# Weighted rows formed directly from turned P tiles, with a new order of the first loads and of the last graph's ends

**Profile.** The page is one execution under the profiler, slowest core; times in us unless marked ns, Lnnn a source line. Parts: engine busy times, 40 slices in busy tenths (PEclk is TensorE's granted clock), DMA queues, the critical chain, the costliest instruction groups (busy, mean ns, idle before and its releaser), DMA issues.

```text
span 152.5 us, 2880 instructions
## 1 busy us (share of the span) xinstructions
PE 144.2 (95%) x682; PEld 97.4 (64%) x682; DVE 132.4 (87%) x458; ACT 138.4 (91%) x297; POOL 91.9 (60%) x156
## 2 busy tenths in 40 slices
PE   5998999999999999999999999999999999999960
PEld 4745557485766758485857667584857667584950
DVE  5479799979999999989999999989999999899691
ACT  3679999999999999999999999999999999999750
POOL 2100062924959597795949596885949498577073
PEclk9999999999999999999999999999999999999997
DMA  5999999999698949597988959494970102202205
GB/s 137 260 368 157 302 203 269 357 363 258 187 264 289 245 148 285 111 336 106 338 132 279 207 186 265 142 301 101 346 110 21 48 0 73 69 0 71 69 0 148
DMA packets 52913, 28.79 MB, mean 189 GB/s; under 512 B 28313, under 2 KB 44702, under 8 KB 52894
## 3 DMA queue, kind: packets, MB, share of 16 engines
q1 hardware_dynamic: 52864, 28.58, 72.0%
q10 hardware_dynamic: 30, 0.01, 0.0%
HBM read 24.38 MB, written 4.19 MB: 187 GB/s over the span
## 4 chain that ended last, share of the span: by engine, by line
PE 86%; DVE 4%; ACT 3%; DMA 2%; issue 1%; POOL 1%; ACTq 0%
PE oT_ps L498 34%; PE pT_ps L490 17%; PE ring L481 9%; PE ring L482 8%; PE ring L483 8%; PE o_ps L507 4%; PE ring L477 3%; DMA a_rows<-in_L_gnn_a_rel_dram 2%; ACT p_sb L643 1%; DVE y_sb L913 1%; ACT near_sb L636 1%; DVE y_sb L886 1%; PE xT_ps L459 1%; ACT pT_sb L651 1%; POOL y_sb L426 1%
## 5 line engine op out<-in xcount | busy, mean ns | idle before, releaser
L498 PE MATMUL oT_ps<-pT_sb,x_sb 128*128 128x512 f32 x120 | 54.0, 593 | 0.0
L643 ACT ACTIVATE p_sb<-e_sb,low_all 128x512 f32<-128x512 f32 x64 | 46.9, 736 | 0.4 <-DVE low_all L856 0.3
L845 DVE SCALAR_TENSOR_TENSOR near_sb<-adj_sb,ring 128x512 f32<-128x512 int32 x56 | 37.7, 678 | 9.5 <-issue 6.1
L856 DVE CUSTOM_DVE_ANT_0 e_sb<-ring,near_sb 128x512 f32<-128x512 f32 x63 | 42.6, 679 | 0.2
L651 ACT COPY pT_sb<-pT_ps 128x512 f32<-128x512 f32 x64 | 36.1, 591 | 3.1 <-PE pT_ps L490 2.5
L490 PEld LDWEIGHTS pT_ps<-ident,p_sb 128*128 128x128 f32 x256 | 30.3, 141 | 13.0 <-issue 7.9
L636 ACT ACTIVATE ring<-ring,c_lift 128x512 f32<-128x512 f32 x56 | 37.3, 674 | 0.3 <-DVE near_sb L845 0.3
L498 PEld LDWEIGHTS oT_ps<-pT_sb,x_sb 128*128 128x128 f32 x120 | 22.6, 189 | 23.5 <-issue 21.6
L490 PE MATMUL pT_ps<-ident,p_sb 128*128 128x128 f32 x256 | 36.2, 273 | 1.0 <-ACT p_sb L643 0.8
L481 PE MATMUL ring<-halves 128*128 128x512 f32 x56 | 26.7, 478 | 0.0
L399 POOL TENSOR_SCALAR y_sb<-y_sb,neg_mean,rstd 128x128 f32<-128x128 f32 x56 | 24.3, 446 | 1.6
(11 more groups left out here) (109 smaller groups left out, 142.7 us busy)
## 6 DMA issues: line engine op xcount, KB each, us to landing
adj_sb<-in_adj_dram SPq DMA_DIRECT2D x15, 1024.0 KB, 5.7
x_sb<-in_x_dram SPq DMA_DIRECT2D x16, 256.0 KB, 5.4
out_dram<-y_sb SPq DMA_DIRECT2D x15, 256.0 KB, 3.2
x_blk<-in_x_dram SPq DMA_DIRECT2D x52, 64.0 KB, 5.4
adj_sb<-in_adj_dram SPq DMA_DIRECT2D x4, 256.0 KB, 5.8
out_dram<-y_sb SPq DMA_DIRECT2D x2, 128.0 KB, 2.1
w_rows<-in_L_gnn_time_w_dram ACTq DMA_DIRECT2D x1, 1.2 KB
a_rows<-in_L_gnn_a_rel_dram ACTq DMA_DIRECT2D x1, 2.5 KB
```

Source lines behind the costliest of these rows:

```text
L498: last = nc.tensor.matmul(oT_ps[:], x_sb[b % XBUF][:, c, :], pT_sb[b % 2][:, c, :, :], start=(c == 0), stop=(c == NT - 1))
L643: nc.scalar.activation(p_sb[k][:, t, :, :].rearrange("p c q -> p (c q)"), e_sb[k][:, t, :], ACT.Exp, bias=low_all[:, at:at + 1], scale=-1. ...
L845: nc.vector.scalar_tensor_tensor(near, adj_sb[b % ADJBUF][:, t, :], -1.0, term, ALU.add, ALU.add).then_inc(adj_added, 1)
L856: nc.vector.tensor_tensor_reduce(out=e_sb[k][:, t, :], in0=score_bank(b, t), in1=near_sb[at % NEARBUF][:], scale=-SLOPE * BIG, scalar=3.0e ...
```

**Starting point.**

- median time of 3: 154.59 us (154.58 to 155.76)
- the profiled execution: 154.33 us, span 152.5 us
- TensorE (PE) busy: 144.2 us, 95% of the span, 682 instructions
- ScalarE (ACT) busy: 138.4 us, 91%
- VectorE (DVE) busy: 132.4 us, 87%
- GpSimd (POOL) busy: 91.9 us, 60%
- chain that ended last: PE 86%, DVE 4%, ACT 3%, DMA 2%
- granted TensorE clock: 0.994 of full

**Computes.**

```python
# x (16, 512, 128) f32, adj (16, 512, 512) int32, 0 or 1 in the drawn inputs
e_struct = einsum('bid,bjd,rd->bijr', hidden, hidden, a_rel)       # hidden = x
e_time   = einsum('bijt,rt->bijr', cos(adj[..., None] * time_w), t_rel)
e        = leaky_relu(e_struct + e_time, 0.2)
sel      = take_along_axis(e, clip(adj - 1, 0, 4)[..., None], -1)[..., 0]
alpha    = softmax(where((adj >= 1) & (adj <= 5), sel, -9e15), -1)
out      = layernorm(x + einsum('bij,bjd->bid', alpha, hidden))
```

**Change tried.** It drops oT_sb, oT_ps and `turn_back`: `weigh(b, t)` now forms rows of tile t directly for all graphs, with the turned P blocks and x as `last_weigh` had them, into one of two o_ps banks. It puts weigh(b, 0) between the third and fourth transpose, and the others at the graph's end; ScalarE's and VectorE's orders are changed along with it. At the start the first x comes in two loads, with a_rel between them, and both are issued by SyncE; the first tile of adj is loaded ahead of the second x, and the filler matmuls are fewer and shorter. On GpSimd the variance of a graph and the `rest` of another come ahead of the root (not in the cut below). In the last graph the third row block is normalized by VectorE instead of GpSimd, and the store of the graph before it is issued by ScalarE instead of SyncE.

```diff
-    WARM_UP = 4
+    WARM_UP = 3
...
-        oT_ps = bank("oT_ps", [P, NT, P])
-        o_ps = bank("o_ps", [P, NT, P])
+        o_ps = [bank(f"o_ps{k}", [P, NT, P]) for k in range(2)]
...
+            load_first_x(0)
+            sp.dma_start(a_rows[:], a_rel).then_inc(a_in, 16)
+            load_first_x(1)
+            load_first_adj(0)
             load_x(1)
-            load_first_adj(0)
             load_first_adj(1)
             load_first_adj(2)
+            load_first_adj(3)
             load_x(2)
-            load_first_adj(3)
             load_adj(1)
...
-                sp.wait_ge(last_y_ready, hi // 2 + 1)
-                if lo == 2:
-                    sp.wait_ge(third_y_ready, 1)
+                sp.wait_ge(last_y_ready, hi)
...
-            k, ky = LAST % 2, LAST % YBUF
-            pool.wait_ge(rstd_ready, LAST + 2)
-            nc.gpsimd.tensor_scalar(y_sb[ky][:, 2, :], y_sb[ky][:, 2, :], mean_var[k][:, 2, 0:1], rstd[k][:, 2:3],
-                                    ALU.subtract, ALU.mult).then_inc(third_y_ready, 1)
...
+            def first_transpose_x(n):
+                pe.wait_ge(first_x_in[n], 16)
+                for t in (2 * n, 2 * n + 1):
                     last = nc.tensor.transpose(first_xT(t), x_sb[0][:, t, :], ident[:])
                 last.then_inc(xT_done, 1)
-                for t in (2, 3):
-                    last = nc.tensor.transpose(first_xT(t), x_sb[0][:, t, :], ident[:])
-                last.then_inc(xT_done, 1)
+
+            def short_blanks(count):
+                for n in range(count):
+                    last = nc.tensor.matmul(pT_ps[1][:, 0, 0:P // 2], blank[:], blank[:, 0:P // 2], start=True, stop=True)
+                last.then_inc(warm, 1)
...
-            def weigh(b):
-                pe.wait_ge(pT_ready, NT * b + NT)
-                if b >= 1:
-                    pe.wait_ge(oT_ready, b)
+            def weigh(b, t):
+                if b >= 3 and t == 0:
+                    pe.wait_ge(x_in[b % XBUF], 16 * (b // XBUF) + (0 if b % XBUF == 0 else 16))
+                pe.wait_ge(pT_ready, NT * b + t + 1)
+                if t == 0 and b == 0:
+                    pe.wait_ge(c_ready, 2)
+                elif t == 0 and b >= 2:
+                    pe.wait_ge(y_added, NT * (b - 1))
+                to = last_o(t) if b == LAST else o_ps[b % 2][:, t, :]
                 for c in range(NT):
-                    last = nc.tensor.matmul(oT_ps[:], x_sb[b % XBUF][:, c, :], pT_sb[b % 2][:, c, :, :],
-                                            start=(c == 0), stop=(c == NT - 1))
-                last.then_inc(oT_done, 1)
-
-            def turn_back(b):
-                pe.wait_ge(oT_ready, b + 1)
-                if b >= 1:
-                    pe.wait_ge(y_added, NT * b)
-                for t in range(NT):
-                    last = nc.tensor.transpose(o_ps[:, t, :], oT_sb[b % 2][:, t, :], ident[:])
-                last.then_inc(o_done, 1)
-
-            def last_weigh(t):
-                b = LAST
-                pe.wait_ge(pT_ready, NT * b + t + 1)
-                for c in range(NT):
-                    last = nc.tensor.matmul(last_o(t), pT_sb[b % 2][:, c, t, :], x_sb[b % XBUF][:, c, :],
+                    last = nc.tensor.matmul(to, pT_sb[b % 2][:, c, t, :], x_sb[b % XBUF][:, c, :],
                                             start=(c == 0), stop=(c == NT - 1))
                 last.then_inc(o_done, 1)
...
+            short_blanks(1)
             pe.wait_ge(ident_ready, 1)
+            first_transpose_x(0)
             pe.wait_ge(a_in, 16)
-            nc.tensor.transpose(o_ps[:, 0, 0:R], a_rows[:], ident[0:R, 0:R]).then_inc(a_done, 1)
-            nc.tensor.matmul(pT_ps[1][:, 0, :], blank[:], blank[:], start=True, stop=True).then_inc(warm, 1)
-            first_transpose_x()
-            for n in range(2):
-                last = nc.tensor.matmul(pT_ps[1][:, 0, :], blank[:], blank[:], start=True, stop=True)
-            last.then_inc(warm, 1)
+            nc.tensor.transpose(o_ps[0][:, 0, 0:R], a_rows[:], ident[0:R, 0:R]).then_inc(a_done, 1)
+            short_blanks(2)
+            first_transpose_x(1)
+            short_blanks(2)
             score(0, 0)
             pe.wait_ge(c_step, 3)
-            nc.tensor.transpose(o_ps[:, 1, 0:R], c_wide[:], ident[0:R, 0:R]).then_inc(c_done, 1)
+            nc.tensor.transpose(o_ps[0][:, 1, 0:R], c_wide[:], ident[0:R, 0:R]).then_inc(c_done, 1)
+            score(0, 1)
             transpose_x(1)
-            score(0, 1)
             score(0, 2)
             score(0, 3)
-            for b in range(LAST):
+            transpose_p(0, 0)
+            score(1, 0)
+            transpose_x(2)
+            transpose_p(0, 1)
+            score(1, 1)
+            transpose_p(0, 2)
+            weigh(0, 0)
+            transpose_p(0, 3)
+            score(1, 2)
+            score(1, 3)
+            weigh(0, 1)
+            weigh(0, 2)
+            weigh(0, 3)
+            for b in range(1, LAST):
                 transpose_p(b, 0)
                 score(b + 1, 0)
-                if b == 0:
-                    transpose_x(2)
-                else:
-                    turn_back(b - 1)
                 transpose_p(b, 1)
                 score(b + 1, 1)
                 transpose_p(b, 2)
-                if b == 0:
-                    score(1, 2)
+                weigh(b, 0)
                 transpose_p(b, 3)
-                if b >= 1:
-                    score(b + 1, 2)
+                score(b + 1, 2)
                 score(b + 1, 3)
-                weigh(b)
+                weigh(b, 1)
+                weigh(b, 2)
+                weigh(b, 3)
             transpose_p(LAST, 0)
             transpose_p(LAST, 1)
-            turn_back(LAST - 1)
-            last_weigh(0)
+            weigh(LAST, 0)
             transpose_p(LAST, 2)
-            last_weigh(1)
+            weigh(LAST, 1)
             transpose_p(LAST, 3)
-            last_weigh(2)
-            last_weigh(3)
+            weigh(LAST, 2)
+            weigh(LAST, 3)
 
...
-                    act.wait_ge(oT_done, b - 1)
+                    act.wait_ge(o_done, NT * (b - 2) + t + 1)
                 nc.scalar.copy(pT_sb[b % 2][:, :, t, :], pT_ps[t % 2][:]).then_inc(pT_ready, 1)
-
-            def copy_oT(b):
-                act.wait_ge(oT_done, b + 1)
-                if b >= 2:
-                    act.wait_ge(o_done, b - 1)
-                nc.scalar.copy(oT_sb[b % 2][:], oT_ps[:]).then_inc(oT_ready, 1)
...
             for b in range(2, LAST):
                 copy_pT(b, 0)
                 exponents(b, 3)
                 copy_pT(b, 1)
                 lift(b + 1, 0)
                 copy_pT(b, 2)
+                lift(b + 1, 1)
                 copy_pT(b, 3)
-                lift(b + 1, 1)
                 exponents(b + 1, 0)
-                lift(b + 1, 2)
                 if b + 3 < B:
                     high(b + 3)
+                lift(b + 1, 2)
                 lift(b + 1, 3)
                 exponents(b + 1, 1)
                 exponents(b + 1, 2)
-                copy_oT(b)
             copy_pT(LAST, 0)
             copy_pT(LAST, 1)
             exponents(LAST, 3)
             copy_pT(LAST, 2)
             copy_pT(LAST, 3)
             late_normal(LAST - 1)
+            act.wait_ge(late_y_ready, NT)
+            act.dma_start(out_v[LAST - 1], y_sb[(LAST - 1) % YBUF][:]).then_inc(stored[(LAST - 1) % YBUF], 16)
...
-            add_adj(2, 0)
-            invert_sums(1)
-            residual(0, 0, 1)
-            row_stats(0, 0, 1)
-            residual(0, 1, 3)
-            row_stats(0, 1, 2)
-            add_up(2, 0)
-            turn_x(4)
-            add_adj(2, 1)
-            add_adj(2, 2)
-            add_adj(2, 3)
-            row_stats(0, 2, 3)
-            residual(0, 3, 4)
-            add_up(2, 1)
-            add_up(2, 2)
-            row_stats(0, 3, 4)
-            add_up(2, 3)
-            moments(0)
-            for b in range(2, LAST - 1):
+            turn_x(3)
+            for b in range(1, LAST):
+                if b >= 2 and b + 3 < B:
+                    turn_x(b + 3)
+                residual(b - 1, 0, 2)
                 add_adj(b + 1, 0)
-                residual(b - 1, 0, 1)
-                invert_sums(b)
-                residual(b - 1, 1, 3)
+                residual(b - 1, 2, 3)
                 add_adj(b + 1, 1)
                 add_up(b + 1, 0)
+                if b == 1:
+                    turn_x(4)
+                row_stats(b - 1, 0, 1)
+                residual(b - 1, 3, 4)
+                add_up(b + 1, 1)
+                row_stats(b - 1, 1, 2)
                 add_adj(b + 1, 2)
-                if b + 3 < B:
-                    turn_x(b + 3)
+                row_stats(b - 1, 2, 3)
                 add_adj(b + 1, 3)
-                row_stats(b - 1, 0, 1)
-                add_up(b + 1, 1)
-                residual(b - 1, 3, 4)
+                row_stats(b - 1, 3, 4)
                 add_up(b + 1, 2)
```

(188 more changed lines are left out.)

1 line of the change is left out of this document (removed).

**Outcome.** The edit saved 3.3% of the run time.

The changed kernel takes 149.84 us (median of 4, 149.32 to 150.59) against 154.86 (median of 4, 154.58 to 155.76): a ratio of 0.967, with a 95% interval of 0.961 to 0.973. The profiled execution took 149.93 us, with a span of 148.0.

What follows compares the result with a forecast made beforehand. The prediction took TensorE to bound every stage. Gains of 5.0 us over 14 periods, 0.8 and 0.2 at the end, 0.4 at the start and 0.2 in the ramp sum to 6.6, so 148.0; it predicted 148.2, range 146.3 to 150.8.

Steps and rivals of the forecast that it cites:

- The step from TensorE's work to its period: Steady graphs: TensorE's period falls from 8.49 to about 8.1 us, taken as 8.13 with some cross waits.
- the gains at the start and at the end: Start: about 0.4 us from x's first half and shorter fillers; end: about 0.8 from VectorE's wait, about 0.2 from third last row.
- the two terms of TensorE's work: Per graph on TensorE: turning back removed (0.44 us); four direct rows take 3.5 to 3.6 against 3.43.
- its worst case: Weight loads don't hide, rows take 1.1 us, TensorE waits for score banks: period 8.9, end about 160.5; slower chance 0.03.
- The size of a period's gain: Steady graphs: 0.36 us for each of 14 periods, 5.0 us in all.
- 0.2 for the ramp: Ramp at the start: it loses its turning back as well, perhaps 0.2 us.
- its own terms: Whole kernel: the gains sum to 6.6 us, so 148.0, while 148.2 was predicted.

**Why the prediction was right, and where its steps failed.**

The prediction was 148.2 us, 146.3 to 150.8, faster by over 1%; 149.84 was measured. Direction and range held. The step from TensorE's work to its period failed, and the gains at the start and at the end were mis-sized.

- **The cause.** It said that TensorE bounds every stage, so that dropping the turning back (0.44 us a graph) and paying 0.1 to 0.2 more for direct rows (a graph's rows formed straight from the turned P tiles) makes the period 8.1 us. The period is 8.09, and the two terms of TensorE's work were right: without the turning back, and 3.57 for four row blocks (0.89 for one, where the last graph had shown 0.87 to 0.90). But the step from the work to the period failed. With direct rows alone the period was 8.55 us and the kernel took 156.11, slower than before by 0.6%. The kernel before was held at 8.49 by a ring, a loop of waits through two engines, just above TensorE's 8.41 of work: the graph's products, a transpose and a score, VectorE's work up to the release of the first of three score banks, and the score of the fourth tile that needs that bank. Removing the turning back shortens TensorE's work and not the ring; direct rows make the ring longer. The main cause of the gain is the pair: direct rows, and the product of the first row block moved ahead of the third and fourth score, which takes 0.89 us out of the ring. These two alone gave 149.82 us, with a period of 8.11. The prediction read 8.4 of 8.49 us as work and left the rest unasked, which was the ring's excess; it named waiting for score banks only in its worst case. That the change held the piece which opens the ring was luck for the forecast, as the prediction gave the new places of the products no part in it.
- **VectorE's new order.** It shortens the ring too. With the product put back to the graph's end and the rest of the change kept, the period was 8.19 us: the ring was still the longer bound, but by 0.1 only. What the moved product is worth in the time of the whole change stays open, as the four executions of that kernel ran from 151.69 to 156.51 us.
- **The size of a period's gain.** 0.36 us for 14 graphs, 5.0 in all, was forecast. From graph 1 to graph 15 it was 6.2 us: 0.40 a graph in the steady part, and more at its two ends, where the kernel before had been slower (8.88 from graph 1 to graph 2, 8.09 after).
- **ScalarE.** It was to come to 7.8 us of work a period and not to become the limit. It did (7.88 busy in 8.09), and it has little room left: with one extra copy a graph the period rises from 8.09 to 8.18 us, and ScalarE is busy in all of it.
- **The end.** 1.0 us was forecast (0.8 for VectorE's earlier start on the graph before the last, 0.2 for the third row block). From the last graph's first transpose to the end it was 0.56. VectorE did start on the graph before the last 0.9 us sooner (0.52 us behind that transpose instead of 1.43), but little of it reached the end: TensorE's own chain through the last graph's transposes and products became the limit (it ends at 142.14, and VectorE takes it up from there). With direct rows, the moved product and the old ends this stretch was 11.2 us, against 11.38 before and 10.82 with the whole change. In these three profiles about 0.2 us thus come from the first two and 0.4 from the new ends.
- **The start.** 0.4 us was forecast as a gain, and 0.2 for the ramp; graph 0's first transpose of P came 2.28 us later. Part is the moment at which TensorE's clock rises, which varies: in three of four profiles with the old start that transpose came at 13.15 to 13.35 and only once at 12.15, and in all three with the new start and its short fillers at 14.43 to 14.53. So 1.1 to 1.3 us belong to the change. The prediction followed the arrival of a_rel, and the first score did start 0.7 us sooner. It overlooked that the second score tile (2.0 us at TensorE's lower level) now stands ahead of the turning of the second x, on which VectorE waits 2.7 us. By graph 2 the new orders of the engines had made it good: its first transpose starts at 31.95, at 31.99 in the kernel that had only the two essential pieces, and at 30.67 with the old start and the new orders behind it. The remaining parts of the change thus come to nothing that the times can show: 149.84 against 149.82.

So the total was near by errors that partly cancel. In the two profiled spans the graphs brought 1.2 us more than forecast, the start and ramp 2.9 less and the end 0.4 less: 4.5 instead of 6.6 us. The forecast of 148.2 also lies 0.2 above what its own terms give (148.0), without a reason.

What stays open: whether the new start costs time in the median (149.02 us with the old one, but the intervals overlap), what sets the moment of TensorE's rise in a given execution and whether the short fillers have a part in it, and what a fourth score bank would do.

**What to carry to other kernels.**

An engine that is busy 95% and stands alone on the chain may still be held by a ring, a loop of waits through another engine, at the same length. Before pricing a removal, add up the loop from a buffer's filling to its release and refilling, and compare it with the engine's own work; shortening only one of two nearly equal bounds gave nothing here (156.11 us against 155.10). When the loop is the longer one, move independent work of the busy engine to where that loop is waiting.

**What the runs showed of the hardware that was not expected.**

- Row products with 128 moving columns and a new weight tile each pass ran at the pace of the 512-column form: 3.57 us for 32 passes of 128 columns against 3.43 for 8 passes of 512. The weight loads (7.48 us of a period of 8.09) stayed hidden.
- TensorE's two levels of clock, 1.2 and 2.4 GHz, show at the start in durations: four transposes take 0.87 us on the chain in the changed kernel, with the lower level lasting to about 11 us, and 0.44 at the upper. The granted clock reads 1.00 in both stretches, so there the durations have to be read. TensorE had been at work since 1.05 us when it rose. The Trainium skill, page TensorE: Matmul & The Clock Gate, section What's actually happening, puts it as "the default state is throttled, and activity releases the throttle". The traces agree that the level rises only after work; of four executions whose starts are the same instructions, one rose before 8 us and three near 10.
- A gain in the ramp can be lost again behind a load: with fillers of 128 columns instead of 64 TensorE reached graph 0's transposes of P 1.5 us earlier, and then waited 1.7 us at about 45 us, with a load of x blocks behind it. The earlier start need not be the reason: with the first row block's product put back and no gain in the ramp (14.46), TensorE waited 3.0 us up to 47.8 us behind the same kind of load, and in the changed kernel not at all.
